# Row maxima and sums cross the partitions by block turns on VectorE and small copies on ScalarE

## The edit

The maxima and sums no longer pass through TensorE. VectorE turns the tile in blocks of 32 x 32, reduces each block row, ScalarE copies the partial results of partition groups 1 to 3 beside those of group 0 (three copies), VectorE reduces these on 32 partitions (for the sums it also takes the reciprocal there), ScalarE copies the result to the other three groups, and a second block turn of the broadcast result puts it on all partitions. The orders of all step kinds are rewritten; one kind is shown.

```diff
-    "odd": ("S0 S1 zPV0 K00 S2 zPV1 S3 zPV2 S4 zPV3 S5 zPV4 K01 K02 K03 K10 K11 zPV5 MT K12 K13 MB zSUM V00 V01 "
-             "K20 K21 K22 K23 V10 V11 V20 V21"),
...
+    "odd": ("zPV0 zPV1 S0 S1 K00 S2 S3 zPV2 S4 S5 K01 K02 zPV3 zPV4 K03 K10 K11 K12 K13 V00 V01 K20 zPV5 V10 V11 "
+             "K21 K22 K23 V20 V21"),
...
-    "odd": "swap0 Q V0 K0 swap1 swap2 K1 exp0 exp1 K2 V1 exp2 V2",
...
+    "odd": "Q gather swap0 fan zsgather zsfan K0 V0 swap1 exp0 exp1 swap2 K1 V1 V2 K2 exp2",
...
-    "odd": ("mask0 mask1 max1 mask2 mask3 mask4 mask5 max2 max3 max4 max5 half sin0 rows cos0 rot0 Q zinv znorm "
-             "sub0 sub1 sub2 cos1 sin1 rot1 cos2 sin2 rot2"),
...
+    "odd": ("mask0 mask1 max1 mask2 mask3 max2 max3 mask4 mask5 max4 max5 half fold top zsfold cos0 sin0 rot0 "
+             "zinv Q fan sub0 sub1 sub2 zsfan znorm cos1 sin1 rot1 sin2 cos2 rot2"),
...
-    key_max = sb("key_max", [ST, 2, GQ])
+    key_max = sb("key_max", [P, 2, GQ])
     key_sum = sb("key_sum", [ST, 2, GQ])
-    tile_sum = sb("tile_sum", [ST, GQ])
-    ones = sb("ones", [ST, P])
-    row_max = sb("row_max", [ROWS, HALVES])
+    tile_sum = sb("tile_sum", [P, GQ])
+    lane_max, lane_sum = (sb(n, [P, P // LANES, GQ // LANES]) for n in ("lane_max", "lane_sum"))
+    top_max, inv_sum = (sb(n, [P, GQ // LANES]) for n in ("top_max", "inv_sum"))
     q_raw = sb("q_raw", [P, 2, GQ])
...
-    o_acc, sums_b, max_b = o_bank[:, 0:GQ], o_bank[:, BANK // 2:BANK // 2 + GQ], m_bank[0:ST, 0:GQ]
+    o_acc, max_b = o_bank[:, 0:GQ], m_bank[:, 0:GQ]
...
-                    nc.gpsimd.tensor_tensor(tile_sum[:, :], key_sum[:, 0], key_sum[:, 1], ALU.add).then_inc(sum_ready, 1)
+                        pool.wait_ge(sum_turned, n)
+                    else:
+                        pool.wait_ge(lanes_set, 1)
+                    nc.gpsimd.tensor_tensor(tile_sum[0:ST, :], key_sum[:, 0], key_sum[:, 1], ALU.add).then_inc(sum_ready, 1)
                 if what == "klo":
...
+                if what == "gather":
+                    act.wait_ge(max_laned, n + 1)
+                    if n:
+
+                        act.wait_ge(max_topped, n)
+                    for a in range(1, P // LANES):
+                        nc.scalar.activation(lane_max[0:LANES, a], lane_max[a * LANES:(a + 1) * LANES, 0], ACT.Copy).then_inc(max_gathered, 1)
+                if what == "fan":
+                    act.wait_ge(max_topped, n + 1)
+                    for a in range(1, P // LANES):
+                        nc.scalar.activation(top_max[a * LANES:(a + 1) * LANES], top_max[0:LANES], ACT.Copy).then_inc(max_fanned, 1)
+                if what == "sgather":
+                    act.wait_ge(sum_laned, n + 1)
+                    if n:
+
+                        act.wait_ge(sum_topped, n)
+                    for a in range(1, P // LANES):
+                        nc.scalar.activation(lane_sum[0:LANES, a], lane_sum[a * LANES:(a + 1) * LANES, 0], ACT.Copy).then_inc(sum_gathered, 1)
+                if what == "sfan":
+                    act.wait_ge(inv_topped, n + 1)
+                    for a in range(1, P // LANES):
+                        nc.scalar.activation(inv_sum[a * LANES:(a + 1) * LANES], inv_sum[0:LANES], ACT.Copy).then_inc(inv_fanned, 1)
...
-        def turn_max(n):
-
-            pe.wait_ge(max_ready, n + 1)
-            for h in range(HALVES):
-                mm = nc.tensor.transpose(m_bank[0:ROWS, h * ST:(h + 1) * ST], key_max[:, 0, h * ROWS:(h + 1) * ROWS], ident[0:ST, 0:ST])
-            mm.then_inc(max_turned, 1)
-
-        def spread_max(n):
-
-            pe.wait_ge(rows_ready, n + 1)
-            for h in range(HALVES):
-                mm = nc.tensor.transpose(m_bank[0:ST, h * ROWS:(h + 1) * ROWS], row_max[:, h:h + 1].broadcast_to([ROWS, ST]),
-                                         ident[0:ROWS, 0:ROWS])
-            mm.then_inc(max_spread, 1)
-
-        def spread_sums(n):
-
-            pe.wait_ge(sum_ready, n + 1)
-            pe.wait_ge(ones_ready, 1)
-            pe.wait_ge(attn_ready, n + 1)
-            nc.tensor.matmul(sums_b, ones[:, :], tile_sum[:, :], start=True, stop=True, skip_group_check=True).then_inc(sums_spread, 1)
...
-        nc.vector.memset(ones[:, :], 1.0).then_inc(ones_ready, 1)
+        nc.vector.memset(tile_sum[:, :], 0.0).then_inc(lanes_set, 1)
+        nc.vector.memset(key_max[:, :, :], LOWEST).then_inc(lanes_set, 1)
...
-            out = key_max[:, :, :] if j == PT - 1 else max_so_far
+            out = key_max[0:ST] if j == PT - 1 else max_so_far
             nc.vector.tensor_tensor(out, so_far, pair_weights(n, j), ALU.max).then_inc(max_steps, 1)
 
         def max_half(n):
+            dve.wait_ge(lanes_set, 2)
             dve.wait_ge(max_steps, (n + 1) * (PT - 1))
-            nc.vector.tensor_tensor(key_max[:, 0], key_max[:, 0], key_max[:, 1], ALU.max).then_inc(max_ready, 1)
-
-        def max_rows(n):
+            nc.vector.tensor_tensor(key_max[0:ST, 0], key_max[0:ST, 0], key_max[0:ST, 1], ALU.max).then_inc(max_halved, 1)
+
+        def lanes(turned):
+            return turned.rearrange("p (c k) -> p c k", k=LANES)
+
+        def fan_lanes(top):
+            return top[:, :, None].broadcast_to([P, GQ // LANES, LANES])
+
+        def fold_max(n):
+            dve.wait_ge(max_halved, n + 1)
+            nc.vector.transpose(key_max[:, 1], key_max[:, 0]).then_inc(max_turned, 1)
             dve.wait_ge(max_turned, n + 1)
-            nc.vector.tensor_reduce(row_max[:, :], m_bank[0:ROWS, 0:HALVES * ST].rearrange("p (h k) -> p h k", h=HALVES),
-                                    AX_X, ALU.max).then_inc(rows_ready, 1)
+            nc.vector.tensor_reduce(lane_max[:, 0], lanes(key_max[:, 1]), AX_X, ALU.max).then_inc(max_laned, 1)
+
+        def top_of_max(n):
+            dve.wait_ge(max_gathered, 3 * (n + 1))
+            nc.vector.tensor_reduce(top_max[0:LANES], lane_max[0:LANES].rearrange("p a c -> p c a"), AX_X, ALU.max).then_inc(max_topped, 1)
+
+        def set_max(n):
+            dve.wait_ge(max_fanned, 3 * (n + 1))
+            nc.vector.transpose(lanes(max_b), fan_lanes(top_max)).then_inc(max_ready, 1)
+
+        def fold_sums(n):
+            dve.wait_ge(sum_ready, n + 1)
+            dve.wait_ge(lanes_set, 2)
+            dve.wait_ge(attn_ready, n + 1)
+            nc.vector.transpose(inv_b[:, :], tile_sum[:, :]).then_inc(sum_turned, 1)
+            dve.wait_ge(sum_turned, n + 1)
+            nc.vector.tensor_reduce(lane_sum[:, 0], lanes(inv_b[:, :]), AX_X, ALU.add).then_inc(sum_laned, 1)
+
+        def invert_sums(n):
+            dve.wait_ge(sum_gathered, 3 * (n + 1))
+            nc.vector.tensor_reduce(inv_sum[0:LANES], lane_sum[0:LANES].rearrange("p a c -> p c a"), AX_X, ALU.add).then_inc(sum_topped, 1)
+            dve.wait_ge(sum_topped, n + 1)
+            nc.vector.reciprocal(inv_sum[0:LANES], inv_sum[0:LANES]).then_inc(inv_topped, 1)
+
+        def set_inv(n):
+            dve.wait_ge(inv_fanned, 3 * (n + 1))
+            nc.vector.transpose(lanes(inv_b[:, :]), fan_lanes(inv_sum)).then_inc(inv_ready, 1)
 
         def shift(n, j):
 
-            dve.wait_ge(max_spread, n + 1)
+            dve.wait_ge(max_ready, n + 1)
             group = pair_weights(n, j * GROUP, GROUP)
-            nc.vector.tensor_tensor(group, group, max_b[:, None, :].broadcast_to([ST, 2 * GROUP, GQ]), ALU.subtract).then_inc(p_shifted, 1)
-
-        def invert_sums(n):
-
-            dve.wait_ge(sums_spread, n + 1)
+            nc.vector.tensor_tensor(group, group, max_b[0:ST, None, :].broadcast_to([ST, 2 * GROUP, GQ]), ALU.subtract).then_inc(p_shifted, 1)
+
+        def normalise(n):
+
```

More of the change, by code:

```diff
@@ L47 @@
 GROUPS = 3
+LANES = 32
 STEPS = B * HKV
@@ L90 @@
 DVE_STEP = {
[13 rows of a table removed]
-             "inv norm"),
[14 rows of a table added]
+             "sub2 zsfan znorm O1 sfold inv sfan norm"),
     "first": "C2 C3 C4 C5 C6 C7 cos0 C8 sin0 C9 rot0 C10 C11 cos1 sin1 rot1 Q B0 B1 cos2 sin2 rot2",
@@ L578, in attention_part @@
     t_ready, t_hi, t_free = sem("t_ready"), sem("c_hi_ready"), sem("t_free")
-    max_steps, max_ready, max_turned, rows_ready, max_spread = (
-        sem(n) for n in ("max_steps", "key_max_ready", "max_turned", "row_max_ready", "max_spread"))
+    max_steps, max_halved, max_turned, max_laned, max_gathered, max_topped, max_fanned, max_ready = (
+        sem(n) for n in ("max_steps", "max_halved", "max_turned", "max_laned", "max_gathered", "max_topped", "max_fanned", "max_ready"))
     p_shifted, p_exp, p_added, p_weighed = (
         sem(n) for n in ("p_shifted", "p_exp_ready", "p_added", "p_weighed"))
-    sum_ready, sums_spread, inv_ready, attn_ready = (
-        sem(n) for n in ("tile_sum_ready", "sums_spread", "inv_ready", "attn_ready"))
+    sum_ready, sum_turned, sum_laned, sum_gathered, sum_topped, inv_topped, inv_fanned, inv_ready, attn_ready = (
+        sem(n) for n in ("tile_sum_ready", "sum_turned", "sum_laned", "sum_gathered", "sum_topped", "inv_topped", "inv_fanned", "inv_ready", "attn_ready"))
```

(24 more changed lines are left out.)

## The program it belongs to

```python
q = (query @ wq).reshape(bs, sq, N_Q_HEADS, D_K).transpose((0, 2, 1, 3))
k = (key @ wk)      # 8 heads, each repeated for 4 query heads
v = (value @ wv)
q = _apply_rope(q, curr_seq_pos)
k = _apply_rope(k, curr_seq_pos)
raw = jnp.einsum('bhqd,bhkd->bhqk', q, k) / scale
masked = raw + mask[...]
attn = jax.nn.softmax(masked, axis=-1)
out = jnp.einsum('bhqk,bhkd->bhqd', attn, v)
...
return out @ wo
```

## Baseline

| what | value |
|---|---|
| time, median of 3 | 1930.5 us |
| profiled execution, time | 1932.59 us |
| its span | 1930.9 us |
| TensorE matmuls busy | 1899.5 us (98%) |
| VectorE busy | 1385.8 us (72%) |
| ScalarE busy | 774.1 us (40%) |
| GpSimd busy | 749.7 us (39%) |
| halving maximum (once a step), first and last start of 64 | 134.4 and 1811.5 us |
| ScalarE copy of 64 x 500 | 583 ns |
| VectorE, idle until the turned maxima arrive, all steps | 49.6 us |

### One profiled run, no edit

The page is one execution under the profiler, slowest core; times in us unless marked ns, Lnnn a source line. Parts: engine busy times, 40 slices in busy tenths (PEclk is TensorE's granted clock), DMA queues, the critical chain, the costliest instruction groups (busy, mean ns, idle before and its releaser), DMA issues. The chain is left out here.

```text
span 1930.9 us, 32856 instructions
## 1 busy us (share of the span) xinstructions
PE 1899.5 (98%) x12452; PEld 1776.4 (92%) x12452; DVE 1385.8 (72%) x2078; ACT 774.1 (40%) x1242; POOL 749.7 (39%) x611
## 2 busy tenths in 40 slices
PE   7989999999999999999999999999999999999998
PEld 6979999999999999999999999999999999999886
DVE  5767668776787768777777768776877778766644
ACT  5643335333443334443344334334434344333422
POOL 5614443334433344433443343443244442444600
PEclk9999999999999999999999999999999999999998
DMA  6720000100010001100010001100011000100270
GB/s 211 256 97 30 26 11 24 52 25 7 26 38 31 18 6 39 37 26 11 24 36 32 16 8 42 32 26 11 24 36 32 15 9 27 49 11 8 87 231 19
DMA packets 54809, 84.33 MB, mean 44 GB/s; under 512 B 11684, under 2 KB 30244, under 8 KB 54664
## 3 DMA queue, kind: packets, MB, share of 16 engines
q1 hardware_dynamic: 53656, 75.92, 12.3%
q10 hardware_dynamic: 1008, 6.42, 0.8%
HBM read 66.62 MB, written 15.71 MB: 43 GB/s over the span
## 5 line engine op out<-in xcount | busy, mean ns | idle before, releaser
L688 POOL TENSOR_TENSOR k_lo<-k_work,k_hi 128x500 fp32r<-128x500 f32 x192 | 258.0, 1344 | 779.1 <-ACT k_hi L758 750.7
L753 ACT ACTIVATE k_work<-low_banks 64x500 f32<-64x500 f32 x384 | 223.8, 583 | 567.0 <-PE low_banks L841 561.3
L858 PE MATMUL low_banks<-wv_hi,cT_hi 128*125 128x256 f32 x1536 | 439.0, 286 | 0.0
L858 PE MATMUL low_banks<-wv_lo,cT_hi 128*125 128x256 f32 x1536 | 431.9, 281 | 0.0
L858 PE MATMUL low_banks<-wv_hi,cT_lo 128*125 128x256 f32 x1536 | 431.2, 281 | 0.0
L1062 DVE TENSOR_TENSOR weights<-t_banks,mask_keys 125x448 f32<-125x448 f32 x384 | 237.6, 624 | 230.2 <-PE t_banks L892 183.5
L927 PE MATMUL o_bank<-weights,v 125*128 125x224 f32 x1536 | 344.1, 353 | 0.0
L841 PE MATMUL low_banks<-cT_hi,wk_hi 128*128 128x500 f32 x768 | 322.0, 419 | 0.0
L719 POOL TENSOR_TENSOR key_sum<-key_sum,weights 125x448 f32<-125x448 f32 x256 | 298.2, 1165 | 31.4 <-POOL key_sum L719 0.4
L841 PE MATMUL low_banks<-cT_hi,wk_lo 128*128 128x500 f32 x768 | 298.9, 389 | 0.0
L841 PE MATMUL low_banks<-cT_lo,wk_hi 128*128 128x500 f32 x768 | 298.4, 389 | 0.0
(11 more groups left out here) (142 smaller groups left out, 2972.2 us busy)
## 6 DMA issues: line engine op xcount, KB each, us to landing
stage<-in_ctx_dram SPq DMA_DIRECT2D x72, 250.0 KB
attn_by_head<-o_sum SPq DMA_DIRECT2D x65, 112.0 KB, 1.7
wq_raw<-in_L_xattn_wq_dram SPq DMA_DIRECT2D x7, 1024.0 KB, 6.1
q_raw<-q_by_head SPq DMA_DIRECT2D x64, 112.0 KB, 2.0
head_rows<-in_ctx_dram SPq DMA_DIRECT2D x24, 250.0 KB
stage<-in_L_xattn_wo_dram SPq DMA_DIRECT2D x4, 1024.0 KB, 5.4
k_work<-in_L_xattn_wo_dram SPq DMA_DIRECT2D x4, 1024.0 KB, 6.6
q_by_head<-head_rows ACTq DMA_DIRECT2D x4, 896.0 KB, 5.2
```

The lines of the kernel that those rows point to most:

```text
L688: nc.gpsimd.tensor_tensor(k[1][:, c * SC:(c + 1) * SC], k_rot[:, s], f32(k[0][:, c * SC:(c + 1) * SC]), ALU.subtract).then_inc(k_lo, 1)
L753: nc.scalar.activation(k_swap[lo * HALF:(lo + 1) * HALF, s], k_banks[(1 - lo) * HALF:(2 - lo) * HALF, s, 0:SC], ACT.Copy).then_inc(k_swapp ...
L858: mm = nc.tensor.matmul(v_banks[0:ST, v_item(pair, m) % 2, t * PAIR:(t + 1) * PAIR], cT[a][:, d, tile * ST:(tile + 1) * ST], w[1][mv][:, d ...
```

## A guess before measuring

TensorE, busy for 98% of the span, was taken to set the pace. From 1930.5 us, 52.5 us of TensorE work came off and 5 us of waits were added: 1883 us, range 1873 to 1906.

## Measured

New time over old: 0.9746, so faster.

The kernel after takes 1880.97 us (median of 4 runs, 1880.05 to 1882.57) against 1930.13 us before (4 runs of the same sessions): a ratio of 0.9746, 95% interval 0.9729 to 0.9763. That is 49.2 us less, and 2.0 us under the 1883 us that were forecast.

A forecast was written before the change was run, and what follows sets the result against it.

The forecast's parts named there:

- That 0.82 us a step leave TensorE, 52.5 us in all: TensorE, each step: turns of the maxima 0.21 us, turns back and matmul with ones 0.61 us; 52.5 us over 64 steps.
- That VectorE gains 0.8 us a step, ScalarE 3, and that neither becomes the bound: VectorE: about 2.8 us in for 1.96 out a step; ScalarE: twelve copies at 250 ns; both keep room.
- The 5 us for TensorE waits: Allowance of 5 us in all for TensorE waiting on score banks or exponentials, as VectorE waits for ScalarE four times a step.
- the sum: Whole kernel: 1930.5 less 52.5 us of TensorE work plus 5 us of waits, giving 1883 us.
- That the new orders leave the waits small: All step kinds: the longer hand-over chain has room, as a step's weighing comes in the next; 5 us of waits allowed.
- its strongest way to slower: VectorE, in order: four ScalarE exchanges at 1.5 us each make its step 27.5 us, score banks late, near 1985 us; slower 0.06.

## Afterwards

### Why the prediction was right, and where it was not

The cause of the outcome: TensorE was busy for 98% of the span and paced every step, and the change takes instructions off it that cost 0.81 us a step. It is shown by putting TensorE work of the same number and shape back into 63 of the 64 steps of the changed kernel as dead work for which nobody waits: that kernel took 1931.2 us, the time before to within 0.1%, where the changed kernel takes 1881.0.

- *That 0.82 us a step leave TensorE, 52.5 us in all, read from the distances between starts.* Right in size: the dead work cost 0.81 us a step (a batch of eight steps 215.15 us against 208.64). With the maxima alone put back on TensorE the kernel took 1911.2 us, 0.45 us a step, so 0.36 are left for the matmul with ones. It mattered to read starts and not busy times: the groups of matmuls taken out had 83.1 us of busy time in the profile (35.4 + 24.1 + 23.6), and putting them back cost 50.3. The Trainium skill ("Perfetto Trace Analysis", Identifying the Most-Contended Engine) calls matmul busy time no good measure of how close TensorE is to its peak, and gives as the reason that pipelined instructions look smaller in the trace. That it misleads holds here; but here they look larger than what they cost, 83.1 us against 50.3.
- *That VectorE gains 0.8 us a step, ScalarE 3, and that neither becomes the bound.* Right: +1.0 us (2.97 in, 1.96 out) and 2.5 us (twelve copies of 207 ns). With the whole crossing left out of VectorE and ScalarE, 171 and 156 us of busy time, the kernel took 1882.8 us. It was hidden entirely.
- *The 5 us for TensorE waits that the exchanges between VectorE and ScalarE bring.* The size is near and the cause is wrong. From the first halving maximum to the last, the dead work adds 51.1 us to the changed kernel and the change takes 44.9 off the kernel before: 6.2 us are given back. TensorE's idle time in this stretch rose from 0.7 to 5.2 us (worked out from its timeline), most of it in front of the context's turns, in waits for VectorE to take the low part out of the bank (1.5 us in two waits before, 5.9 in nine after). It stays when the crossing is left out (6.8 us) and when the dead work is put back (6.7), so neither the exchanges make it nor that TensorE gets there sooner. The new orders do: without crossing it is 6.8 us in them and 1.5 in the old ones. By the tables, the new turn step puts the second piece of the context directly behind a score pair, where the old one had a weighing between, so TensorE comes to the bank before VectorE has freed it. The rows below are such a place. (The crossing in the old orders brings 5.7 us of such waits too, at other pieces.) The last 1.7 of the 6.2 us are not located. The old orders give something back as well: taking TensorE's work and the crossing out of them shortened seven of the eight steps of a batch by 0.66 to 0.82 us, and the eighth, from the step that turns the next batch's context to the one behind it, by 0.03. There TensorE comes sooner to the ring of two score banks; the waits listed in front of the turns of the mask, 1.4 us in seven places, are a part of it.
- *What the sum left out:* the ends. The stretch behind the last halving maximum shrank from 119.4 to 115.5 us, of which 0.8 are the last step's own turns and matmul, and the start of the first fell by 1.2 us (134.4 to 133.2). Steps and ends together: 44.9 + 1.2 + 3.9 = 50.0 us of span. Most of the 3.9 us goes with the turns of the maxima: with these alone put back on TensorE the stretch is 118.8 us, and both kernels that have them show TensorE waiting 1.8 us there, in front of the output projection, for VectorE's low part of the attention output, which the kernel after does not. The 1.2 us at the start need not be of the change: in the other changed kernels the first halving maximum starts anywhere between 130.8 and 132.7 us.
- *That the time came within 2.0 us of the forecast owes something to luck.* The steps brought 44.9 us where the sum had 47.5, and the ends, which it did not have, made up for it with 5.1.
- *That the new orders leave the waits small,* which was taken for granted. The orders are not the source of the gain: without any crossing, the old orders took 1882.5 us and the new ones 1882.8. But they are its condition. With the crossing put into the old orders near the places of what it replaces, the kernel took 1927.1 us. With the new tables for just two of the kinds of step it took 1889.0. The danger that the prediction named as its strongest way to slower, VectorE held back in its order until TensorE's banks come late, is real, though it struck elsewhere than named: TensorE waited 14.1 us for the banks of the keys, and 4.9 for those of the scores. It was avoided by placement, and not by spare capacity (VectorE was at 75% in the 1927 us kernel and at 77% in the fast one).

The timeline of the kernel after in a turn step: TensorE turns a piece of context into one of the two banks, makes a score pair in the other, and stands for 0.63 us until VectorE has taken the low part out of the first.

```profile
926.87 0.59 PE L896 MATMUL t_banks<-ident,stage 125*128 125x125 f32 x4
...
927.50 0.59 ACT L767 ACTIVATE cT_hi<-t_banks 128x500 fp32r<-128x500 f32 x1 [3.75 <-PE t_banks L896]
...
927.96 0.27 PE L919 MATMUL t_banks<-q_lo,k_hi 128*125 128x224 f32 x1
928.13 0.68 DVE L1022 TENSOR_TENSOR cT_lo<-t_banks,cT_hi 128x500 fp32r<-128x500 f32 x1 [0.20 <-ACT cT_hi L767]
...
928.86 0.65 PE L896 MATMUL t_banks<-ident,stage 125*128 125x125 f32 x4 [0.63 <-DVE cT_lo L1022]
```

### What to carry to other kernels

Where one engine is full and its rows follow without a gap, an instruction taken off it is worth the distance between starts, not its duration, and work of several times that length may go to engines with room. Room is not enough, though: an engine that runs in order must reach each operation before the full engine needs what stands behind it, so a new hand-over wants a place of its own in the order, first of all in the steps where banks are scarce. To learn whether time comes from work or from waits, put the work back dead and leave the crossing out: two runs that frame the answer.

### What the runs showed of the hardware that was not expected

A short idle stretch of TensorE can cost more than itself, and need not. In the kernel with the crossing in the old orders, whose steps otherwise ran at a granted clock of 1.00, TensorE stood idle for 1.89 to 2.26 us once in each of seven batches. Behind six of these stretches the clock fell to 0.50 for a few us, and the same matmuls took 0.62 us instead of 0.39; behind the first, of 1.89 us like five of the others, it stayed at 1.00. It also stayed at 1.00 behind 3.05 us of idleness near the end of the kernel without the crossing, and behind the waits of 0.6 us in the turn steps of the kernel after. What decides between the two is not shown here.

The halving maximum of VectorE, which reads two operands from SBUF, took 391 to 393 ns in all 64 steps before and 381 to 821 ns after (mean 444). Eight of the 64 are long (775 to 821 ns), and in each of them GpSimd adds up its sums at the same moment; the other 56 took at most 393 ns. One of the eight:

```profile
988.92 0.82 DVE L1084 TENSOR_TENSOR key_max<-key_max 125x224 f32<-125x224 f32 x1
```

```profile
988.84 0.66 POOL L731 TENSOR_TENSOR tile_sum<-key_sum 125x224 f32<-125x224 f32 x1
```

In another step the maximum started at 1014.57 us, with GpSimd's sum long over, and took 0.39 us. The Trainium skill ("Advanced Engine Details and Errata", Miscellaneous Facts) states that GpSimd shares a read and a write interface with VectorE and conflicts with VectorE instructions that have two SBUF inputs; these rows agree, though no run here isolated it, and one maximum (at 154.39 us) ran beside such a sum for 0.23 us and took 392 ns all the same. Moving work in time can thus change its price. The mean of VectorE's low part of the queries fell as well, from 519 to 368 ns, but in the same orders without the crossing it was 508, so the orders alone do not do that.
